# The last stage of a graph-attention layer moved into the attention's block, with the last tail cut into four tiles

## The chip, the cores and the metric

The kernel runs on one core of a Trainium2 chip. The metric is the device time of one execution in microseconds (us), from its start to its end. The profiler also records one execution instruction by instruction; its **span** reaches from the first to the last instruction and is a little shorter than that execution's own device time. The engines are PE (TensorE, matrix products), DVE (VectorE), ACT (ScalarE), POOL (GpSimd) and SP (SyncE, which here only starts transfers). Each runs its own list of instructions in the order in which it is written, and the engines meet only through semaphores.

## The reference

One layer of a graph network over n = 4096 nodes with 256 features, 8 heads of 32, and a feed-forward part of width 1024, all in fp32 (the masks apart):

```python
mask = adj.astype(jnp.float32) + jnp.eye(n)
q, k, v = (h @ Wq.T + bq), (h @ Wk.T + bk), (h @ Wv.T + bv)   # each as (n, 8, 32)
scores = einsum('nhd,mhd->hnm', q, k) / sqrt(32)
scores = where(mask[None] == 0, -1e9, scores)
attn = softmax(scores, axis=-1)
ctx = einsum('hnm,mhd->nhd', attn, v).reshape(n, 256)
h1 = layer_norm(h + ctx @ Wo.T + bo, ln1_g, ln1_b)
ff = relu(h1 @ W1.T + b1) @ W2.T + b2
out = layer_norm(h1 + ff, ln2_g, ln2_b)
```

## The kernel before, in words

All instructions are written out in Python, so their order on each engine is the order of the text. The program has two blocks, and a block ends with a barrier that all five engines must reach.

**First block: attention.** The work is cut into `UNITS` = 128 units; a unit is one head for a pair of query tiles (2 x 128 rows) against all 4096 keys. For a unit v, PE makes scores in the two wide banks `score_ps` (`score`, L643), DVE adds the mask and takes the row maximum (`mask_scores`, L784), ACT takes four exponentials of 2048 columns each (`exponent`, L757). Then PE turns the exponentials, 128 x 128 at a time, in 16 *fills* of four transposes (`turn`, L679). The fills go round four banks, `turn_ps`. Of the four fills of each quarter k, ACT copies 0, 1 and 3 to `turned_sb` (L745) and DVE copies fill 2 (L807). `weigh` (L695) multiplies the turned weights with the values, DVE copies the result out (`copy_ctx`, L828), PE turns it (`turn_sums`, L709), DVE adds the four parts (`add_tiles`, L838), and after each fourth unit `normalize` (L850) divides by the row sums and SP stores the rows to `ctx_rows` in DRAM (`store_pair`, L552). The parts of neighbouring units are interleaved: while unit v is turned, the scores of v + 1 are made. ACT's order for a unit is exponentials (0,0), (0,1), (1,0), then four copies, exponential (1,1), then eight copies. Unit 127 is the last; no scores are made beside it.

Near the end of this block SP already loads the weights, the biases, and blocks 0 and 1 of `ctx_rows` and of x. They lie in the place of the attention's keys, so these transfers wait until the scores of units 124 to 126 are made. At the block's end SP waits until the last rows of `ctx_rows` are stored; then comes the barrier (the branches of L136).

**Second block: the last stage.** Its tiles and its eight banks are allotted anew. It goes over `BLOCKS` = 8 blocks of 512 rows. For a block b: `turn_ctx` (PE, L966, 8 transposes), a copy to `ctx_t` by ACT (L1038), `project` (PE, L976, the product with Wo), the first normalization `ln1` (DVE, L1084 to L1123, with one square root by ACT, L1050), `turn_h1` (PE, L985), a copy to `h1_t` by ACT (L1045), `up` (PE, L995), a relu by ACT (L1067), `down` (PE, L1006), the second normalization `ln2` (DVE, the same lines), a store of 512 rows by SP (L924). PE's order is: blocks 0 and 1 up to `project`, `turn_h1(0)`, and then for each block `turn_ctx(b+1)`, `up(b)`, `project(b+1)`, `down(b)`, `turn_h1(b+1)`. One function, `norm`, serves both normalizations. It works on 512 rows at once, in four tiles of 128: for each half, bias and residual are added and the statistics taken; then follow the aggregation (`mean_var`, L1096), `var_eps` (L1098), centring and gain (L1102), the reciprocal of the root, four small steps that sharpen it (L1110 to L1119), and the last product and shift (L1123). After the last block nothing is left to lie beside its `ln2` and its store.

Of the kernel before, what the change touches and what calls it, by code (L numbers as in the profile page):

```python
# [5 lines left out]
def build_gnn_layer(nc, x, x_cols_dram, adj, Wq, bq, Wk, bk, Wv, bv, Wo, bo, W1, b1, W2, b2,  # L6
# [56 lines left out]
    with whole:  # L63
# [7 lines left out]
        with ExitStack() as shared:  # L71
# [9 lines left out]
            b1_cols = sb("b1_cols", [P, FB])  # L81
        sb, bank, sem = allocators(whole)
# [53 lines left out]
        with ExitStack() as stage:  # L136
# [380 lines left out]

            block = stage.enter_context(nc.Block())

            @block.sync  # L520
            def _(sp):
# [94 lines left out]
                for i in range(2):  # L616
                    sp.wait_ge(ctx_stored[i], 16 * TILES * GROUPS // 2)

# [7 lines left out]
            def _(pe):  # L626
# [88 lines left out]
                for v in range(UNITS + 1):  # L715
# [15 lines left out]
                    weigh(v)  # L731

            @block.scalar
            def _(act):
# [27 lines left out]
                for v in range(UNITS):  # L762
# [10 lines left out]
                    exponent(v + 1, 0, 0)  # L773

            @block.vector
            def _(dve):
# [78 lines left out]
                for v in range(UNITS + 2):  # L855
# [20 lines left out]
        with ExitStack() as stage:  # L876
            sb, bank, sem = allocators(stage)
            ctx_t = sb("ctx_t", [P, KB, BANK])
            h1 = [sb(f"h1_{i}", [P, SUB, D]) for i in range(2)]
            h1_t = [sb(f"h1_t{i}", [P, KB, BANK]) for i in range(2)]  # L880
            hidden = sb("hidden", [P, FB, BANK])
            pre = [sb(f"pre{i}", [P, SUB, D]) for i in range(2)]
            stats = [sb(f"stats{i}", [P, SUB, 6]) for i in range(2)]
            mean_var = [sb(f"mean_var{i}", [P, SUB, 2]) for i in range(2)]
            var_eps = [sb(f"var_eps{i}", [P, SUB]) for i in range(2)]
            idle = sb("idle", [P, 1])
            std = [sb(f"std{i}", [P, SUB]) for i in range(2)]
            std_inv = [sb(f"std_inv{i}", [P, SUB]) for i in range(2)]
            newton = [sb(f"newton{i}", [P, SUB]) for i in range(2)]
            final = [sb(f"final{i}", [P, SUB, D]) for i in range(2)]  # L890
            turn_ps = [bank(f"c_turn_ps{i}") for i in range(2)]
            wo_ps = [bank(f"wo_ps{i}") for i in range(2)]
            up_ps = [bank(f"up_ps{i}") for i in range(2)]
            down_ps = [bank(f"down_ps{i}") for i in range(2)]

            ctx_turned = sem("ctx_turned")
            ctx_copied = sem("ctx_copied_c")
            h1_turned = sem("h1_turned")
            h1_copied = sem("h1_copied")
            wo_done = sem("wo_done")  # L900
            wo_read = sem("wo_read")
            h1_ready = sem("h1_ready")
            up_done = sem("up_done")
            up_read = sem("up_read")
            down_done = sem("down_done")
            down_read = sem("down_read")
            ln_step = sem("ln_step")
            std_ready = sem("std_ready")
            final_ready = sem("final_ready")
            out_stored = [sem(f"out_stored{i}") for i in range(2)]  # L910
            PAIRS = BLOCKS // 2

            block = stage.enter_context(nc.Block())

            @block.sync
            def _(sp):
                def load(b, par):
                    sp.wait_ge(wo_read, 2 * b - 2)
                    sp.dma_start(ctx_in_sb[par][:, :, :], token_block(ctx_dram, b)).then_inc(ctx_in[par], 16)
                    sp.dma_start(x_in_sb[par][:, :, :], token_block(x, b)).then_inc(xr_in[par], 16)  # L920

                def store(b, par):
                    sp.wait_ge(final_ready, b + 1)
                    sp.dma_start(token_block(out, b), final[par][:, :, :]).then_inc(out_stored[par], 16)  # L924
# [256 lines left out]
```

## Time and profile before

| what | us |
|---|---|
| device time, median of 3 runs | 2281.05 |
| the 3 runs | 2280.06, 2281.05, 2284.98 |
| the profiled execution's own device time | 2282.16 |
| its span | 2280.3 |
| PE busy in the span | 2244.7 |
| ACT, DVE, POOL busy | 1923.8, 1863.3, 1009.8 |

How to read it: the profiled execution took 1.86 us more than its span, and stands 1.1 us above the median. PE is busy for 98% of the span. The attention fills about the first 1992 us of it, the last stage the rest.

### The profile page before, as it was taken

The page shows a single profiled execution, that of the slowest core. Times are in us where ns is not written, and L with a number is a line of the kernel's source. Part 1 is how long each engine was busy: PE and PEld are TensorE (multiplying, and loading weights), DVE is VectorE, ACT ScalarE, POOL GpSimd, SP SyncE. Part 2 cuts the span into 40 slices and gives each one's busy share as a digit, 9 for nine tenths or more (in the row PEclk, how much of TensorE's full clock was granted, in tenths as well). Part 3 has the DMA queues.
Part 4 walks back from the last instruction along what each step waited for, and adds up shares of the span by engine and source line. Part 5 has one row for each costly group of instructions (what it writes and reads, how often), then busy time and mean ns, then how long its engine had stood idle before and what let it go on. Part 6 is the DMA issues. An engine that isn't in the chain of part 4 may idle for free. (4 is left out here: it accounts for less than half of the span.)

```text
span 2280.3 us, 50408 instructions
## 1 busy us (share of the span) xinstructions
PE 2244.7 (98%) x19968; PEld 1766.3 (77%) x19968; DVE 1863.3 (82%) x3776; ACT 1923.8 (84%) x2724; POOL 1009.8 (44%) x592
## 2 busy tenths in 40 slices
PE   8999999999999999999999999999999999899997
PEld 4688888888888888888888888888888888667665
DVE  4788888988888888888888988888898888645544
ACT  4499999999999999999999999999999999822221
POOL 6175555555555555555555555555555551000000
PEclk9999999999999999999999999999999999999999
DMA  9632222222222222276222222222222220301110
GB/s 310 225 116 83 86 83 85 78 83 82 80 86 84 82 82 87 78 181 171 87 87 87 87 87 87 87 84 88 82 80 84 82 82 27 98 21 53 56 38 19
DMA packets 152279, 208.80 MB, mean 92 GB/s; under 512 B 16880, under 2 KB 77296, under 8 KB 151280
## 3 DMA queue, kind: packets, MB, share of 16 engines
q1 hardware_dynamic: 151120, 201.39, 29.7%
q0 software_dynamic: 928, 4.19, 0.5%
q8 instruction: 161, 2.64, 0.5%
q14 instruction: 70, 0.57, 0.1%
HBM read 178.26 MB, written 23.07 MB: 88 GB/s over the span
## 5 line engine op out<-in xcount | busy, mean ns | idle before, releaser
L118 POOL TENSOR_SCALAR mask<-adj_part 128x512 bf16<-128x512 int32 x504 | 967.5, 1925 | 877.9 <-DMA adj_part<-in_adj 679.9
L784 DVE CUSTOM_DVE_ANT_0 exps<-score_ps,mask 128x1024 f32<-128x1024 f32 x1024 | 1220.8, 1220 | 39.9 <-PE score_ps L643 26.9
L757 ACT ACTIVATE exps<-exps,neg_max 128x2048 f32<-128x2048 f32 x512 | 1020.4, 1997 | 3.3 <-DVE neg_max L795 3.3
L679 PEld LDWEIGHTS turn_ps<-ident,exps 128*128 128x128 f32 x8192 | 917.5, 140 | 54.4 <-ACT exps L757 2.3
L679 PE MATMUL turn_ps<-ident,exps 128*128 128x128 f32 x8192 | 956.8, 272 | 2.8 <-ACT turned_sb L745 2.5
L745 ACT ACTIVATE turned_sb<-turn_ps 128x512 f32<-128x512 f32 x1536 | 830.8, 597 | 77.5 <-PE turn_ps L679 65.9
L643 PE MATMUL score_ps<-k_stack,q_stack 128*128 128x512 f32 x2048 | 611.1, 420 | 1.5 <-DVE part_max L784 1.5
L695 PE MATMUL turn_ps<-turned_sb,v_sb 128*32 128x256 f32 x8192 | 468.6, 381 | 0.0
L643 PEld LDWEIGHTS score_ps<-k_stack,q_stack 128*128 128x128 f32 x2048 | 336.7, 189 | 117.0 <-issue 53.4
L695 PEld LDWEIGHTS turn_ps<-turned_sb,v_sb 128*32 128x32 f32 x8192 | 253.1, 110 | 175.3 <-issue 21.1
L807 DVE COPY turned_sb<-turn_ps 128x512 f32<-128x512 f32 x512 | 351.2, 686 | 7.5 <-PE turn_ps L679 7.5
L828 DVE COPY ctx_cols<-turn_ps 128x256 f32<-128x256 f32 x128 | 54.3, 425 | 173.8 <-PE turn_ps L695 173.8
L1006 PE MATMUL down_ps<-w_cols,hidden 128*128 128x256 f32 x512 | 112.0, 379 | 1.6 <-ACT hidden L1067 1.6
L995 PE MATMUL up_ps<-h_t,w_cols 128*128 128x512 f32 x256 | 112.0, 595 | 1.5 <-ACT h_t L1045 1.5
L1006 PEld LDWEIGHTS down_ps<-w_cols,hidden 128*128 128x128 f32 x512 | 97.1, 190 | 16.3 <-ACT hidden L1067 3.2
L1067 ACT ACTIVATE hidden<-up_ps,b_cols 128x512 f32<-128x512 f32 x64 | 44.0, 687 | 67.7 <-PE up_ps L995 67.7
L757 ACT ACTIVATION_READ_ACCUMULATOR exps<-exps,neg_max 128x1 f32 x512 | 98.0, 191 | 0.0
L995 PEld LDWEIGHTS up_ps<-h_t,w_cols 128*128 128x128 f32 x256 | 48.0, 190 | 60.0 <-issue 57.4
L784 DVE DVE_READ_ACCUMULATOR2_ANT part_max<- 128x1 f32 x1024 | 84.8, 83 | 0.0
L1045 ACT ACTIVATE h_t<-c_turn_ps 128x512 f32<-128x512 f32 x16 | 8.7, 595 | 81.4 <-PE c_turn_ps L985 81.4
L371 PE MATMUL turn_ps<-exps,w_cols 128*128 128x512 f32 x128 | 60.2, 624 | 9.8 <-DMA exps<-in_x_T 6.8
L1084 DVE TENSOR_TENSOR pre<-wo_ps,row_bo 128x256 f32<-128x256 f32 x32 | 12.0, 416 | 60.8 <-PE wo_ps L976 60.6
(57 smaller groups left out, 666.8 us busy)
## 6 DMA issues: line engine op xcount, KB each, us to landing
adj_part<-in_adj SPq DMA_DIRECT2D x496, 256.0 KB, 2.8
q_stack<-q_halves SPq DMA_DIRECT2D x256, 64.0 KB, 2.3
q_halves<-turned_sb SPq DMA_DIRECT2D x16, 512.0 KB, 4.7
k_stack<-k_halves SPq DMA_DIRECT2D x16, 512.0 KB, 8.5
exps<-in_x_T SPq DMA_DIRECT2D x8, 512.0 KB, 11.7
k_stack<-exps SPq DMA_DIRECT2D x32, 128.0 KB, 6.2
k_halves<-turned_sb SPq DMA_DIRECT2D x8, 512.0 KB, 5.3
ctx_rows<-ctx_rows_sb SPq DMA_DIRECT2D x64, 64.0 KB, 2.5
```

What stands on the lines that cost most here:

```text
L118: nc.gpsimd.tensor_scalar(mask[buf][:, c * CONV:(c + 1) * CONV], adj_part[c % 2][:, :], 0.0, MASKED, ALU.is_equal, ALU.mult).then_inc(adj_ ...
L371: last = nc.tensor.matmul(turn_ps[n % TURN_BANKS][:, :], w_cols[w][:, c, f * P:(f + 1) * P], x_cols[b][:, c, :], start=(c == 0), stop=(c = ...
L643: last = nc.tensor.matmul(score_ps[s][:, c * BANK:(c + 1) * BANK], q_stack[pair_buf + s][:, h, :], k_stack[h][:, k * WIDE + c * BANK:k * W ...
L679: last = nc.tensor.transpose(bank_of(v, FILLS * k + f)[:, j * P:(j + 1) * P], part[:, kt * P:(kt + 1) * P], ident[:, :])
L695: last = nc.tensor.matmul(bank_of(v, WEIGHED_FILL)[j * DK:(j + 1) * DK, 0:PAIRED * P], v_sb[:, head, c * SUB + j, :], turned_sb[c][:, j, : ...
L745: nc.scalar.activation(turned_sb[c][:, :, s, :], bank_of(v, FILLS * k + f)[:, :].rearrange("p (j n) -> p j n", j=SUB), ACT.Copy).then_inc( ...
L757: nc.scalar.activation(exps[s][:, cols], exps[s][:, cols], ACT.Exp, bias=neg_max[:, b, s:s + 1], scale=1.0, accum_out=half_sums[:, b, half ...
L784: nc.vector.tensor_tensor_reduce(out=exps[s][:, part_of(u, k)], in0=score_ps[s][:, :], in1=mask[u // GROUP % 2 * PAIRED + s][:, k * WIDE:( ...
L807: nc.vector.tensor_copy(turned_sb[c][:, :, s, :], bank_of(v, FILLS * k + BY_DVE)[:, :].rearrange("p (j n) -> p j n", j=SUB)).then_inc(dve_ ...
L828: nc.vector.tensor_copy(ctx_cols[:, :], bank_of(v, WEIGHED_FILL)[:, 0:PAIRED * P]).then_inc(ctx_copied, 1)
L995: last = nc.tensor.matmul(up_ps[m % 2][:, :], w1_cols[:, c, m * P:(m + 1) * P], h1_t[par][:, c, :], start=(c == 0), stop=(c == KB - 1))
L1006: last = nc.tensor.matmul(down_ps[k][:, s * D:(s + 1) * D], hidden[:, m, (2 * k + s) * P:(2 * k + s + 1) * P], w2_cols[:, m, :], start=(m ...
```

## The change

The second block is gone: what the engines did there is written as functions (`back_sync`, `back_tensor`, `back_scalar`, `back_vector`) that are called at the end of the same block, with no barrier between. The tiles of the last stage are allotted at the start beside the weights, in the place where the attention's keys, queries and masks lie later, and its banks are the attention's own: `wo_ps` and the bank of `turn_h1` are the four banks of `score_ps`, `up_ps` and `down_ps` the four of `turn_ps`. The loops over units stop before the last unit, and the last unit is written out, with block 0's `turn_ctx`, `project` and first normalization between its parts. Block 0's `ctx_t` is copied by DVE, no longer by ACT. In the last block `down_last` gives each of the four 128-row tiles a bank of its own, `ln2_last` normalizes tile after tile, and SP stores each tile by itself. `norm` is cut into `norm_half` and `norm_rest`, with the same instructions as before.

```diff
+            wo_ps = [score_ps[0][:, i * BANK:(i + 1) * BANK] for i in range(2)]
+            c_turn_ps = [score_ps[1][:, i * BANK:(i + 1) * BANK] for i in range(2)]
+            LAST = UNITS - 1
+            up_ps = [bank_of(LAST, WEIGHED_FILL - 2), bank_of(LAST, SUMS_FILL)]
+            down_ps = [bank_of(LAST, WEIGHED_FILL), bank_of(UNITS, SUMS_FILL)]
+
+            tail_ps = [down_ps[0], down_ps[1], up_ps[0], up_ps[1]]
...
+            def back_sync(sp):
...
+                store(BLOCKS - 2, 0)
+                for q in range(SUB):
+                    sp.wait_ge(tail_ready, q + 1)
+                    sp.dma_start(out[ds((BLOCKS - 1) * BANK + q * P, P), :],
+                                 final[1][:, q, :]).then_inc(out_stored[1], 16)
...
+                    pe.wait_ge(ctx_in[par], 8 * (b - par) + 16)
+                    if first:
+
+                        pe.wait_ge(masked, PASSES * UNITS)
...
+                def down_last(b):
+                    pe.wait_ge(up_read, FB * b + FB)
+                    pe.wait_ge(down_read, 2 * b)
+                    for q in range(SUB):
+                        for m in range(FB):
+                            last = nc.tensor.matmul(tail_ps[q][:, 0:D], hidden[:, m, q * P:(q + 1) * P],
+                                                    w2_cols[:, m, :], start=(m == 0), stop=(m == FB - 1))
+                        last.then_inc(tail_down, 1)
...
+            def back_vector(dve):
+                def ctx_copy(b):
+                    for c in range(KB):
+                        dve.wait_ge(c_ctx_turned, 2 * b + c + 1)
+                        if b > 0:
+                            dve.wait_ge(wo_done, 2 * b)
+                        nc.vector.tensor_copy(ctx_t[:, c, :], wo_ps[c][:, :]).then_inc(c_ctx_copied, 1)
...
+                def ln2_last(b, par):
...
+                    for q in range(SUB):
+                        last = nc.vector.tensor_tensor(pre[1][:, q, :], h1[par][:, q, :], rows_of["b2"][:, :], ALU.add)
+                    last.then_inc(ln_step, 1)
+                    dve.wait_ge(ln_step, ln2_before(b, True) + 1)
+                    for q in range(SUB):
+                        done = TAIL_STEPS * q
+                        x1, one = pre[1][:, q, :], slice(q, q + 1)
+                        dve.wait_ge(tail_down, q + 1)
+                        nc.vector.tensor_tensor(x1, tail_ps[q][:, 0:D], x1,
+                                                ALU.add).then_inc(tail_step, 1)
...
+                        dve.wait_ge(tail_root, q + 1)
+                        nc.vector.reciprocal(std_inv[1][:, one], std[1][:, one]).then_inc(tail_step, 1)
...
+                back_sync(sp)
...
-                for v in range(UNITS + 1):
+                for v in range(LAST):
...
+                turn_ctx, project, turn_h1, back_step = back_tensor(pe)
+                pe.wait_ge(wts_in, 48)
+                turn_ctx(0, 0, True)
+                turn(LAST, 0, 0, 1, 2, 3)
+                project(0)
+                turn(LAST, 1, 0, 1, 2, 3)
+                turn(LAST, 2, 0, 1, 2, 3)
+                turn(LAST, 3, 0, 1, 2, 3)
+                turn_sums(LAST)
+                weigh(LAST)
+                turn_ctx(1, 1, False)
+                project(1)
+                turn_h1(0, 0)
+                turn_sums(UNITS)
+                blockwise(pe, back_step)
...
+                ctx_copy, root, h1_copy, back_step = back_scalar(act)
+                act.wait_ge(rows_in, 16 * (len(row_names) + 1))
+                root(0, 0)
+                ctx_copy(1)
+                h1_copy(0, 0, True)
+                blockwise(act, back_step)
+                for q in range(SUB):
+                    act.wait_ge(tail_step, TAIL_STEPS * q + 4)
+                    nc.scalar.activation(std[1][:, q:q + 1], var_eps[1][:, q:q + 1], ACT.Sqrt).then_inc(tail_root, 1)
...
-                for v in range(UNITS + 2):
+                for v in range(LAST):
...
+                add_tiles(LAST - 2)
+                normalize(LAST - 2)
+                add_sums(LAST - 1)
+                invert_sums(LAST - 1)
+                copy_ctx(LAST - 1)
+                ctx_copy(0)
+                copy(LAST, 0)
+                copy(LAST, 1)
                 dve.wait_ge(rows_in, 16 * (len(row_names) + 1))
+                dve.wait_ge(xr_in[0], 16)
+                first_half(0)
+                copy(LAST, 2)
+                first_half(1)
+                copy(LAST, 3)
+                first_rest()
+                add_tiles(LAST - 1)
+                normalize(LAST - 1)
+                add_sums(LAST)
+                copy_ctx(LAST)
+                invert_sums(LAST)
+                add_tiles(LAST)
+                normalize(LAST)
+                blockwise(dve, back_step)
+                ln2_last(BLOCKS - 1, 1)
...
-        with ExitStack() as stage:
-            sb, bank, sem = allocators(stage)
...
-            block = stage.enter_context(nc.Block())
...
```

How the instructions stand now is shown at three places. The first is PE, from the start of the last unit (`exps` are its exponentials, `turned_sb` their turned copies). Before:

```order
L679 MATMUL turn_ps<-ident,exps 128x128 x64
L709 MATMUL turn_ps<-ident,ctx_cols 128x128 x2
L695 MATMUL turn_ps<-turned_sb,v_sb 32x256 x32
L709 MATMUL turn_ps<-ident,ctx_cols 128x128 x2
L136 UNCONDITIONAL_BRANCH
L955 UNCONDITIONAL_BRANCH
L966 MATMUL wo_ps<-ident,ctx_in_sb 128x128 x8
L976 MATMUL wo_ps<-wo_cols,ctx_t 128x256 x8
L966 MATMUL wo_ps<-ident,ctx_in_sb 128x128 x8
L976 MATMUL wo_ps<-wo_cols,ctx_t 128x256 x8
L985 MATMUL c_turn_ps<-ident,h_0 128x128 x8
L995 MATMUL up_ps<-h_t,w_cols 128x512 x16
```

Now, where `score_ps` stands for `wo_ps` and `c_turn_ps`, and `turn_ps` also for `up_ps`:

```order
L616 MATMUL score_ps<-ident,ctx_in_sb 128x128 x8
L1022 MATMUL turn_ps<-ident,exps 128x128 x16
L626 MATMUL score_ps<-wo_cols,ctx_t 128x256 x8
L1022 MATMUL turn_ps<-ident,exps 128x128 x48
L1052 MATMUL turn_ps<-ident,ctx_cols 128x128 x2
L1038 MATMUL turn_ps<-turned_sb,v_sb 32x256 x32
L616 MATMUL score_ps<-ident,ctx_in_sb 128x128 x8
L626 MATMUL score_ps<-wo_cols,ctx_t 128x256 x8
L635 MATMUL score_ps<-ident,h_0 128x128 x8
L1052 MATMUL turn_ps<-ident,ctx_cols 128x128 x2
L648 MATMUL turn_ps<-h_t,w_cols 128x512 x16
```

The branches are gone; block 0's eight transposes stand ahead of the unit's 64, and its projection behind the first 16 of them. The second place is DVE in the last unit. Before:

```order
L838 TENSOR_REDUCE ctx_rows_sb<-turn_ps 128x2x32
L815 TENSOR_TENSOR row_sum<-half_sums 128x2
L828 COPY ctx_cols<-turn_ps 128x256
L807 COPY turned_sb<-turn_ps 128x4x128
L822 RECIPROCAL inv_sum<-row_sum 128x2
L807 COPY turned_sb<-turn_ps 128x4x128 x3
L838 TENSOR_REDUCE ctx_rows_sb<-turn_ps 128x2x32
```

Now, from block 0's copies on:

```order
L732 COPY ctx_t<-score_ps 128x512 x2
L1177 COPY turned_sb<-turn_ps 128x4x128 x2
L737 TENSOR_TENSOR pre<-score_ps,row_bo 128x256 x2
L741 TENSOR_TENSOR pre<-pre,x_in_sb 128x512
L745 BN_STATS stats<-pre 128x6 x2
L1177 COPY turned_sb<-turn_ps 128x4x128
L737 TENSOR_TENSOR pre<-score_ps,row_bo 128x256 x2
L741 TENSOR_TENSOR pre<-pre,x_in_sb 128x512
L745 BN_STATS stats<-pre 128x6 x2
L1177 COPY turned_sb<-turn_ps 128x4x128
L748 MEMSET idle 128x1
```

One half of the normalization stands behind the second copy, the other behind the third, and the rest behind the fourth. The third place is the end of DVE's list, the second normalization of the last block. Before, from its aggregation on:

```order
L1096 BN_AGGR mean_var<-stats 128x2 x4
L1098 TENSOR_SCALAR var_eps<-mean_var 128x4
L1102 SCALAR_TENSOR_TENSOR pre<-pre,mean_var,row_g 128x256 x4
L1107 RECIPROCAL std_inv<-std 128x4
L1110 TENSOR_TENSOR newton<-std_inv 128x4
L1113 TENSOR_TENSOR newton<-newton,var_eps 128x4
L1116 TENSOR_SCALAR newton<-newton 128x4
L1119 TENSOR_TENSOR std_inv<-std_inv,newton 128x4
L1123 SCALAR_TENSOR_TENSOR final<-pre,std_inv,row_s 128x256 x4
```

Now, for the last tile; `std_inv`, `newton` and `var_eps` are columns of 128x1 there, and the eleven rows stand four times:

```order
L813 TENSOR_TENSOR pre<-turn_ps,pre 128x256
L816 BN_STATS stats<-pre 128x6
L818 BN_AGGR mean_var<-stats 128x2
L820 TENSOR_SCALAR var_eps<-mean_var 128x1
L822 SCALAR_TENSOR_TENSOR pre<-pre,mean_var,row_g 128x256
L826 RECIPROCAL std_inv<-std 128x1
L828 TENSOR_TENSOR newton<-std_inv 128x1
L831 TENSOR_TENSOR newton<-newton,var_eps 128x1
L834 TENSOR_SCALAR newton<-newton 128x1
L837 TENSOR_TENSOR std_inv<-std_inv,newton 128x1
L840 SCALAR_TENSOR_TENSOR final<-pre,std_inv,row_s 128x256
```

What stood once for all four tiles stands once for each. The sum with the residual has moved: `h1` and the bias b2 are added ahead of the last product, in four instructions of L806.


## Rows read from the trace of the kernel before

**Rows 1.** The page: the line above its first part.

```profile
span 2280.3 us, 50408 instructions
```

**Rows 2.** The chain of work that ended last, in order of time, last stage: start, length, what.

```profile
2013.23 14.02 PE up_ps L995 x32
...
2042.96 0.87 PE wo_ps L966 x8
...
2057.70 3.45 PE wo_ps L976 x16
...
2240.98 14.02 PE up_ps L995 x32
...
2255.76 14.10 PE down_ps L1006 x64
```

**Rows 3.** Busy time by stretch, last column but two the granted clock: last unit, first projection.

```profile
1976.00:1991.60 15.60, 12.28 (x137) 9.30 (x132) 4.22 (x10) 11.04 (x18) 0.00 (x0) 1.00 0.01 2
...
1997.40:2003.70 6.30, 6.22 (x16) 4.75 (x16) 2.23 (x6) 0.00 (x0) 0.00 (x0) 0.59 0.00 0
```

**Rows 4.** Timeline of the last unit: start, length, engine, line, operation; in brackets idle before.

```profile
1976.15 0.66 PE L679 MATMUL turn_ps<-ident,exps 128*128 128x128 f32 x4
...
1978.90 2.04 ACT L745 ACTIVATE turned_sb<-turn_ps 128x512 f32<-128x512 f32 x4
...
1980.81 2.02 ACT L757 ACTIVATE exps<-exps,neg_max 128x2048 f32<-128x2048 f32 x1
...
1983.55 3.25 PE L679 MATMUL turn_ps<-ident,exps 128*128 128x128 f32 x28 [1.57 <-ACT turned_sb L745]
...
1984.65 0.69 DVE L807 COPY turned_sb<-turn_ps 128x512 f32<-128x512 f32 x1 [2.81 <-PE turn_ps L679]
...
1986.94 3.66 PE L695 MATMUL turn_ps<-turned_sb,v_sb 128*32 128x256 f32 x64
```

**Rows 5.** Timeline between the last unit and the last stage.

```profile
1992.54 0.81 SPq L552 DMA_DIRECT2D ctx_rows<-ctx_rows_sb  x2
...
1995.22 1.51 PE L966 MATMUL wo_ps<-ident,ctx_in_sb 128*128 128x128 f32 x8 [3.63 <-PEq L136]
...
1997.42 6.22 PE L976 MATMUL wo_ps<-wo_cols,ctx_t 128*128 128x256 f32 x16 [0.69 <-ACT ctx_t L1038]
```

**Rows 6.** Timeline of the first normalization and of block 1's projection.

```profile
2005.31 1.07 PE L966 MATMUL wo_ps<-ident,ctx_in_sb 128*128 128x128 f32 x8 [1.67 <-DVE pre L1088]
...
2005.99 0.18 DVE L1096 BATCH_NORM_AGGREGATE mean_var<-stats 128x2 f32<-128x6 f32 x1
...
2006.40 0.17 DVE L1098 TENSOR_SCALAR var_eps<-mean_var 128x4 f32<-128x4 f32 x1
...
2007.12 1.28 ACT L1050 ACT_TABLE_LOAD   x1
...
2007.16 3.72 PE L976 MATMUL wo_ps<-wo_cols,ctx_t 128*128 128x256 f32 x16 [0.79 <-ACT ctx_t L1038]
...
2008.42 0.21 ACT L1050 ACTIVATE std<-var_eps 128x4 f32<-128x4 f32 x1
...
2011.40 1.09 PE L985 MATMUL c_turn_ps<-ident,h 128*128 128x128 f32 x8 [0.52 <-DVE h L1123]
```

**Rows 7.** Timeline of DVE behind the last matrix product.

```profile
2269.88 0.76 DVE L1084 TENSOR_TENSOR pre<-down_ps,row_b 128x256 f32<-128x256 f32 x2 [4.54 <-PE down_ps L1006]
...
2271.39 0.75 DVE L1092 BATCH_NORM_STATS2 stats<-pre 128x6 f32<-128x256 f32 x2
...
2274.26 0.17 DVE L1107 RECIPROCAL std_inv<-std 128x4 f32<-128x4 f32 x1
...
2275.26 1.67 DVE L1123 SCALAR_TENSOR_TENSOR final<-pre,std_inv,row_s 128x256 f32<-128x256 f32 x4
```

**Rows 8.** Transfers in 2274:2281 (first row) and 1992:1996: KB each, median us to landing.

```profile
out_h<-final SPq DMA_DIRECT2D x1, 512.0 KB, 2.9
...
ctx_rows<-ctx_rows_sb SPq DMA_DIRECT2D x2, 64.0 KB, 1.6
```

More of the change, by code:

```diff
@@ L81, in build_gnn_layer @@
             b1_cols = sb("b1_cols", [P, FB])
+            ctx_t = sb("ctx_t", [P, KB, BANK])
+            h1 = [sb(f"h1_{i}", [P, SUB, D]) for i in range(2)]
+            h1_t = [sb(f"h1_t{i}", [P, KB, BANK]) for i in range(2)]
+            hidden = sb("hidden", [P, FB, BANK])
+            pre = [sb(f"pre{i}", [P, SUB, D]) for i in range(2)]
+            stats = [sb(f"stats{i}", [P, SUB, 6]) for i in range(2)]
+            mean_var = [sb(f"mean_var{i}", [P, SUB, 2]) for i in range(2)]
+            var_eps = [sb(f"var_eps{i}", [P, SUB]) for i in range(2)]
+            idle = sb("idle", [P, 1])
+            std = [sb(f"std{i}", [P, SUB]) for i in range(2)]
+            std_inv = [sb(f"std_inv{i}", [P, SUB]) for i in range(2)]
+            newton = [sb(f"newton{i}", [P, SUB]) for i in range(2)]
+            final = [sb(f"final{i}", [P, SUB, D]) for i in range(2)]
         sb, bank, sem = allocators(whole)
@@ new lines, in build_gnn_layer @@
+            down_read = sem("down_read")
+            ln_step = sem("ln_step")
+            std_ready = sem("std_ready")
+            final_ready = sem("final_ready")
+            tail_down = sem("tail_down")
+            tail_step = sem("tail_step")
+            tail_root = sem("tail_root")
+            tail_ready = sem("tail_ready")
+            TAIL_STEPS = 10
+            out_stored = [sem(f"out_stored{i}") for i in range(2)]
+            wo_ps = [score_ps[0][:, i * BANK:(i + 1) * BANK] for i in range(2)]
@@ new lines, in back_scalar, with h1_copy, root, step @@
+            def back_scalar(act):
+                def ctx_copy(b):
+                    for c in range(KB):
+                        act.wait_ge(c_ctx_turned, 2 * b + c + 1)
+                        act.wait_ge(wo_done, 2 * b)
+                        nc.scalar.activation(ctx_t[:, c, :], wo_ps[c][:, :], ACT.Copy).then_inc(c_ctx_copied, 1)
+                def h1_copy(b, par, early):
+                    for c in range(KB):
+                        act.wait_ge(h1_turned, 2 * b + c + 1)
+                        if not early:
+                            act.wait_ge(up_done, FB * (b - 1))
+                        nc.scalar.activation(h1_t[par][:, c, :], c_turn_ps[c][:, :], ACT.Copy).then_inc(h1_copied, 1)
+                def root(w, before):
+                    act.wait_ge(ln_step, before + 11)
+                    nc.scalar.activation(std[w][:, :], var_eps[w][:, :], ACT.Sqrt).then_inc(std_ready, 1)
+                def step(b, par, first, last):
+                    if not (first or last):
+                        ctx_copy(b + 1)
+                    for m in range(FB):
+                        if m == 2 and not first:
+                            root(1, ln2_before(b - 1, False))
+                        act.wait_ge(up_done, FB * b + m + 1)
+                        if not first:
+                            act.wait_ge(down_done, 2 * b)
+                        nc.scalar.activation(hidden[:, m, :], up_ps[m % 2][:, :], ACT.Relu,
+                                             bias=b1_cols[:, m:m + 1]).then_inc(up_read, 1)
+                    if not last:
+                        root(0, ln1_before(b + 1))
+                        h1_copy(b + 1, 1 - par, first)
+                return ctx_copy, root, h1_copy, step
```

433 lines of the change are left out of this document (201 added, 232 removed).

## The prediction

> **What bounds the kernel now.** I read the page first: a span of 2280.3 us [rows 1], with PE busy for nearly all of it. So only those stretches matter in which PE has nothing to do, or waits for a chain through other engines. The chain that ended last shows where they are. From the first `up` at 2013.23 to the last at 2240.98 it stays on PE: 227.75 us for seven blocks, 32.5 us each [rows 2]. The change leaves PE's work in this stretch as it is. Two stretches are left: from the last unit to 2013.23, and from the end of the last `down` at 2255.76 + 14.10 = 2269.86 [rows 2] to the end.
>
> In the first, the timeline shows the last unit begin on PE at 1976.15 and end with `weigh` at 1986.94 + 3.66 = 1990.60 [rows 4]. The last rows go out at 1992.54, and only behind the barrier, at 1995.22, does PE begin with block 0 [rows 5]. From there it walks down a chain, transposes, copy, projection, normalization, in which one engine works at a time. The projection takes 6.22 us [rows 5], where the same sixteen matrix instructions take 3.45 us in the chain of the steady blocks [rows 2]. The granted clock there is 0.59 of 2.4 GHz on the mean, so mostly the lower level of 1.2 GHz, after an idle stretch of 3.63 us, while it was 1.00 in the last unit, with PE busy for 12.28 of 15.60 us [rows 3, 5]. In the second stretch DVE alone works, from 2269.88 to 2275.26 + 1.67 = 2276.93 [rows 7]; then one transfer of 512 KB has to land.
>
> **The change, part one: start of the last stage.** I follow PE's new order. Ahead of the unit's transposes stand block 0's eight, 0.87 us [rows 2]: 1977.02. The unit's transposes run at 3.25 / 28 = 0.116 us each [rows 4]; sixteen take 1.86 us: 1978.88. Then comes `project(0)`. Its input, `ctx_t`, is copied by DVE in two copies of 0.69 us [rows 4], the first from 1976.15 + 0.66 (four transposes until their reader may start, [rows 4]), so ready at 1978.2: covered by the sixteen transposes. If that cover were gone, each us by which `ctx_t` is late would be a us on PE. The projection takes 3.45 us: 1982.33.
>
> Here the change costs something. Behind the projection stands the first fill of the second quarter, which ACT copies as the fourth of four copies, and behind it on ACT stands the last exponential, for which half of the following fills wait. Before, the fourth copy began at 1978.90 + 3/4 of (1980.81 - 1978.90) = 1980.33 [rows 4]. Now the fill is readable at 1982.33 + 0.66 = 1982.99. So the last exponential is **2.66 us** late, and I let all that follows in the unit shift by this: turning to 1989.61, `weigh` to 1993.26. DVE does not add to it. Half a normalization is 0.76 + 0.75 us and the sum between them, from 2269.88 to 2271.39 + 0.75 = 2.26 us [rows 7]. Its first half lies between copies of the second and third fill and is done by about 1986.9, before the third copy's old time 1984.65 [rows 4] plus 2.66 = 1987.31. The second half ends at 1987.31 + 0.69 + 2.26 = 1990.26, so the fourth copy ends at 1990.95. It is needed by the last eighth of `weigh`, at 1989.61 + 7/8 of 3.66 = 1992.81. That leaves 1.9 us.
>
> Then block 1. From its transposes to its projection took 2007.16 - 2005.31 = 1.85 us [rows 6], copies by ACT included: the projection starts at 1995.11. ACT has to be free for these copies from about 1994.0. It first loads a table and takes the root, now without cover by block 0's copies: the rest of the normalization starts at 1990.95, `var_eps` is ready 2006.40 + 0.17 - 2005.99 = 0.58 us later [rows 6], the load takes 2008.42 - 2007.12 = 1.30 us and the root 0.21 [rows 6], so 1993.04: in time by 0.9 us. The projection takes 3.45 us: 1998.56. h1 comes 2011.40 - 2008.42 = 2.98 us after the root's start [rows 6], at about 1995.8, so `turn_h1(0)` no longer waits for it. From `turn_h1(0)` to `up(0)` took 2013.23 - 2011.40 = 1.83 us [rows 2, 6]: `up(0)` starts at 2000.39, where it started at 2013.23. **Gain 12.8 us.**
>
> The Trainium skill ("ScalarE: Activation LUTs", section "What ACT_TABLE_LOAD costs") speaks against moving the load onto this path: a switch costs the load of about 1.28 us and a drain of about 1.38 us. The trace agrees with the load (1.28 us) and shows no drain of that size between it and the root, which starts 1.30 us after the load's start [rows 6]. By the page the root would be ready some 1.4 us later than by the row, past the 0.9 us of slack, and the gain would be an estimated 12.3 us.
>
> What else is moved costs nothing that PE sees. Unit 127's last `turn_sums` stands behind `turn_h1(0)` on PE, and the last `add_tiles` and `normalize` behind it on DVE, so SP stores the last rows at about 2001, later than at 1992.54 [rows 5]. Behind this store SP's queue holds the loads of block 2, which PE needs only after `down(0)`, 28 us later. Also queued behind `add_tiles` is block 1's first normalization. It starts about 9 us earlier than before, and PE needs it after `down(0)` too. Nothing on POOL's queue moves.
>
> **Part two: the tail.** PE's last product is still 32 matrix calls in 14.10 us, now 3.52 us for each tile in turn. For one tile DVE needs, with half the time of two and a quarter of four [rows 7], and the single aggregation and `var_eps` [rows 6]: the sum with `h1` 0.38, statistics 0.375, aggregation 0.18, `var_eps` 0.17, ACT's root 0.21 (the centring of 0.42 lies beside `var_eps`' end and the root), from the reciprocal to the last product 2275.26 - 2274.26 = 1.00, last product 0.42. That is 2.74; with 0.2 allowed for the hand-overs between them, 2.94 us. It is less than 3.52, so no tile waits for the one before it, and only the fourth tile's 2.94 us stand behind PE, in place of 2276.93 - 2269.86 = 7.07. **Gain 4.1 us.** The four sums of `h1` and b2 lie beside `up(7)`.
>
> Last, the store that ends the span is 128 KB. No row has this size. 64 KB landed after 1.6 us and 512 KB after 2.9 [rows 8]: these are the bounds, and by bytes between them 1.8 us. **Gain 1.1 us** (0 to 1.3). The three stores before it start 3.5 us apart, and each is landed before the next.
>
> **Sum.** 12.8 + 4.1 + 1.1 = 18.0 us. The profiled execution took 2282.16 us for its span of 2280.3 [rows 1], so it would take 2264.2. It stands 1.1 us above the median of the runs shown (2281.05) and by their mean (2282.03); from the median it would be 2263.0. I take 2263.5.
>
> **The rivals.** *Half clock in the last unit.* If the new waits let the granted clock fall there, as they did behind the barrier, both projections take 6.22 instead of 3.45 us [rows 2, 5]: 5.5 us less gain, 2269. Against it: PE gets 0.87 + 3.45 us more work in the last unit, while that grows by 2.66, so its busy share rises from 79% to 91%, and at 79% the clock was 1.00 [rows 3].
>
> *Slower.* The same mechanism, but lasting into the last stage. 3.45 us of work become 6.22 at the lower clock, 0.8 us lost for each us of work. The gain of 18 us is eaten after 22 us of work at this level, and with 28 us, most of one block (32.5), the kernel is 0.2% slower, 2286. For it: the clock has fallen once in this place [rows 3]. Against it: block 1's projection, 10 us after the fall, took 3.72 us again [rows 6], so the fall was short.
>
> *Better.* The unit's 2.66 us are lost because the projection is counted whole. Were part of it hidden in waits that PE had anyway (1.57 us in [rows 4]) and the tail shorter by the hand-overs, the gain would be up to 21 us: 2260.5.
>
> *No change of note.* The gain of the start is given back when the last stage takes 2.6 us more per block, because its banks are now parts of the attention's, and a reader holds a bank that PE wants. Against it: the same pairs of banks alternate, with the same waits. 2281.
>
> **Chances.** The forecast (2260.5 to 2267) 0.70, half clock or another loss of this size (2267 to 2275) 0.15, better 0.08, no change 0.03, slower 0.04. What a measurement of this kernel can tell from no change is about 0.2%, 4.6 us: so faster 0.93, same 0.03, slower 0.04. The range, 2260 to 2269, takes in the bounds of the store, the first rival's 5.5 us, and 2 us of the 5 by which the runs shown differ; it leaves out the far part of each case.
>
> **What would show it.** Right: no branch between the units and the last stage; a gap of about 2.7 us on ACT between the third and fourth copy of the last unit; `weigh` ending at about 1993.3; `up(0)` at about 2000.4; 32.5 us per block after that; DVE's end about 3 us behind PE's; four stores, the last landing in about 1.8 us. Wrong: a granted clock under 1 between 1976 and 2030; `project(0)` waiting for `ctx_t`; the root later than block 1's transposes; tiles of the tail that queue on DVE behind each other.

## The result: 0.9921 of the time before, and the profile after

The changed kernel takes 2265.07 us (median of 4 runs, 2262.88 to 2266.31), the kernel before in its runs beside it 2282.98 us (4 runs, 2280.06 to 2284.98). The ratio is 0.9921, with a 95% interval of 0.9909 to 0.9933: faster by 17.9 us. The profiled execution took 2262.88 us, its span 2260.8 us.

First the timeline of the changed kernel, from the start of the last unit (the eight transposes of block 0 at 1974.79) to the first `up`. The columns are start, length, engine, line, operation, and in brackets the idle time before it and what ended that.

```profile
1974.79 1.09 PE L616 MATMUL score_ps<-ident,ctx_in_sb 128*128 128x128 f32 x8
...
1977.46 3.62 PE L626 MATMUL score_ps<-wo_cols,ctx_t 128*128 128x256 f32 x16
1977.54 1.55 ACT L1105 ACTIVATE turned_sb<-turn_ps 128x512 f32<-128x512 f32 x3
...
1981.56 0.60 ACT L1105 ACTIVATE turned_sb<-turn_ps 128x512 f32<-128x512 f32 x1 [2.47 <-PE turn_ps L1022]
1982.05 2.00 ACT L1117 ACTIVATE exps<-exps,neg_max 128x2048 f32<-128x2048 f32 x1
...
1988.16 3.66 PE L1038 MATMUL turn_ps<-turned_sb,v_sb 128*32 128x256 f32 x64
1988.65 0.67 DVE L1177 COPY turned_sb<-turn_ps 128x512 f32<-128x512 f32 x1
...
1989.90 1.28 ACT L708 ACT_TABLE_LOAD   x1 [1.26 <-DVE var_eps L752]
1991.20 0.21 ACT L708 ACTIVATE std<-var_eps 128x4 f32<-128x4 f32 x1
...
1991.75 1.09 PE L616 MATMUL score_ps<-ident,ctx_in_sb 128*128 128x128 f32 x8
...
1992.44 1.09 ACT L696 ACTIVATE ctx_t<-score_ps 128x512 f32<-128x512 f32 x2 [1.04 <-PE score_ps L616]
1993.58 3.72 PE L626 MATMUL score_ps<-wo_cols,ctx_t 128*128 128x256 f32 x16 [0.74 <-ACT ctx_t L696]
...
1998.91 4.56 PE L648 MATMUL turn_ps<-h_t,w_cols 128*128 128x512 f32 x10 [0.52 <-ACT h_t L703]
```

From the unit's start S to the first `up` it is now 1998.91 - 1974.79 = **24.12 us**; before it was 2013.23 - 1976.15 = 37.08 [rows 2, 4]. The price that was forecast stands in the middle: ACT waits 2.47 us for its fourth copy, behind the projection, and `weigh` ends at S + 17.03 instead of S + 14.45 [rows 4].

The granted clock of these stretches (last column but two; 1.00 is TensorE's full clock of 2.4 GHz), which was 0.59 at the first projection before [rows 3]:

```profile
1974.80:1991.80 17.00, 15.50 (x159) 13.06 (x155) 10.97 (x29) 12.47 (x20) 0.00 (x0) 1.00 0.01 1
1991.80:1998.90 7.10, 5.86 (x37) 4.92 (x34) 3.42 (x14) 2.17 (x4) 0.00 (x0) 1.00 0.01 2
```

The chain that ended last, first and last `up` and the last product:

```profile
1998.91 14.02 PE turn_ps L648 x32
...
2226.68 14.02 PE turn_ps L648 x32
2241.46 14.10 PE turn_ps L672 x64
```

From `up` to `up` it is 227.77 us, and was 227.75 [rows 2]. PE ends at 2255.56. The timeline of what follows, the last tile's first and last steps and its root:

```profile
2255.57 0.42 DVE L813 TENSOR_TENSOR pre<-turn_ps,pre 128x256 f32<-128x256 f32 x1 [0.40 <-PE turn_ps L672]
...
2256.90 0.20 ACT L1143 ACTIVATE std<-var_eps 128x1 f32<-128x1 f32 x1 [3.25 <-DVE var_eps L820]
...
2258.14 0.48 DVE L840 SCALAR_TENSOR_TENSOR final<-pre,std_inv,row_s 128x256 f32<-128x256 f32 x1
```

And the last stores in the view of the transfers:

```profile
out_h<-final SPq DMA_DIRECT2D x4, 128.0 KB, 1.7
```

DVE ends 2258.62 - 2255.56 = **3.06 us** behind PE (7.07 before), and the span ends 2260.8 - 2258.62 = **2.2 us** behind DVE (2280.3 - 2276.93 = 3.4 before). The bracket of 0.40 at the last tile says that DVE waited for PE, not for its own tile before.

The three parts are 12.96 + 4.01 + 1.19 = 18.2 us. The two spans differ by 19.5; the other 1.36 us is the unit's start, 1974.79 against 1976.15. It is not the change's: the changed kernel run again starts its unit at 1975.96 (first experiment below).

### The profile page after: what moved, and what is told of

The parts are those of the page before. It is cut to its first block, busy times and chain, and to the rows that moved or that the text cites. A ratio compares the mean times of both kernels' runs of the same rounds, so it can differ in the third digit from the quotient of the medians.

```text
span 2260.8 us, 50422 instructions
## 1 busy us (share of the span) xinstructions
PE 2241.0 (99%) x19968; PEld 1765.6 (78%) x19968; DVE 1867.9 (83%) x3797; ACT 1923.2 (85%) x2725; POOL 1008.9 (45%) x592
## 4 chain that ended last, share of the span: by engine, by line
PE 97%; DMA 1%; ACT 1%; DVE 0%; issue 0%; SPq 0%; ACTq 0%
PE turn_ps L1022 39%; PE score_ps L986 22%; PE turn_ps L1038 20%; PE turn_ps L648 5%; PE turn_ps L662 4%; PE turn_ps L384 2%; PE score_ps L626 1%; PE turn_ps L1052 1%; DMA k_halves<-turned_sb 1%; PE turn_ps L397 1%; PE turn_ps L672 1%; ACT k_stack L435 0%; PE score_ps L616 0%; DMA exps<-in_x_T 0%; PE score_ps L635 0%; ACT turned_sb L429 0%
## 5 line engine op out<-in xcount | busy, mean ns | idle before, releaser
L648 PE MATMUL turn_ps<-h_t,w_cols 128*128 128x512 f32 x256 | 112.0, 596 | 1.3 <-ACT h_t L703 1.3
L719 ACT ACTIVATE hidden<-turn_ps,b_cols 128x512 f32<-128x512 f32 x64 | 44.0, 687 | 67.7 <-PE turn_ps L648 67.7
L662 PE MATMUL turn_ps<-w_cols,hidden 128*128 128x256 f32 x448 | 97.9, 380 | 0.8 <-ACT hidden L719 0.8
L662 PEld LDWEIGHTS turn_ps<-w_cols,hidden 128*128 128x128 f32 x448 | 85.2, 190 | 13.0 <-ACT hidden L719 1.6
L648 PEld LDWEIGHTS turn_ps<-h_t,w_cols 128*128 128x128 f32 x256 | 48.1, 190 | 59.7 <-issue 57.3
L703 ACT ACTIVATE h_t<-score_ps 128x512 f32<-128x512 f32 x16 | 8.7, 597 | 82.2 <-PE score_ps L635 82.2
L1208 DVE TENSOR_REDUCE ctx_rows_sb<-turn_ps 128x64 f32<-128x256 f32 x128 | 53.7, 419 | 3.5 <-PE turn_ps L1052 3.5
```

Source lines behind the costliest of these rows:

```text
L648: last = nc.tensor.matmul(up_ps[m % 2][:, :], w1_cols[:, c, m * P:(m + 1) * P], h1_t[par][:, c, :], start=(c == 0), stop=(c == KB - 1))
L662: last = nc.tensor.matmul(down_ps[k][:, s * D:(s + 1) * D], hidden[:, m, (2 * k + s) * P:(2 * k + s + 1) * P], w2_cols[:, m, :], start=(m ...
```

## The experiments

Two lengths are read from each trace: from S, PE's first instruction in the last unit or beside it, to the first `up` (37.08 before, 24.12 after), and what lies behind PE's end. Where no ratio is given, the variant was executed once, and only its trace is read.

**The changed kernel again.** No edit.

> The changed kernel itself, beside its variant. Theory: 24.1 us from the unit's start to the first up, 3.06 us from PE's end to DVE's end and 2.2 us from there to the span's end, as in its first profile, whatever the whole span is: what differs between its executions lies ahead of the last unit. Rival: the parts differ from run to run by as much as the whole does (3 us). The ratio to the kernel before should be 0.992.

Ratio 0.9910 (0.9894 to 0.9927). Its timeline, S and the first `up`:

```profile
1975.96 1.09 PE L616 MATMUL score_ps<-ident,ctx_in_sb 128*128 128x128 f32 x8
...
2000.08 3.27 PE L648 MATMUL turn_ps<-h_t,w_cols 128*128 128x512 f32 x7 [0.52 <-ACT h_t L703]
```

Again 24.12 us, to the hundredth; DVE ends 3.06 us behind PE and the span 2.2 us behind DVE. S itself moved by 1.17 us between two executions of one kernel. Two variants below that leave this part alone have 24.13 us. So where the granted clock stays at 1.00, lengths from S tell tenths of a microsecond apart, while single executions of one kernel differ by 3 us and more.

What moves S begins in the first 60 us. The kernel before takes 10.52 us there for twenty of PE's projection products, and so does the changed kernel run again:

```profile
48.90 10.52 PE L371 MATMUL turn_ps<-exps,w_cols 128*128 128x512 f32 x20 [2.91 <-DVE turned_sb L456]
...
48.48 10.52 PE L384 MATMUL turn_ps<-exps,w_cols 128*128 128x512 f32 x20 [2.92 <-DVE turned_sb L469]
```

In the first profile of the changed kernel they took 8.82 us, at a granted clock of 1.00 (0.84 in the kernel before) and after a wait of 2.09 us. So this difference lies between executions and not between the kernels.

**The tail alone**, in the kernel before (`down_last`, `ln2_last`, four roots, four stores as in the change).

```diff
...
+            tail_ps = [down_ps[0], down_ps[1], up_ps[0], up_ps[1]]
...
-                    down(b, first)
+                    if last:
+                        down_last(b)
+                    else:
+                        down(b, first)
...
-                ln2(BLOCKS - 1, 1, False, True)
+                ln2_last(BLOCKS - 1, 1)
...
```

> The kernel before with the tail alone: last block by tiles, each with its bank, root and store; the barrier and the last stage's own block stay. Theory: the two parts of the change don't touch each other, so this gives the tail's 4.0 us on DVE and 1.2 us of the store, 5.2 us: a ratio of 0.9977. Rival: the tail gains only because the banks and tiles lie elsewhere in the changed kernel: then nothing, 1.000.

Ratio 0.9983 (0.9974 to 0.9992), which holds the 0.9977. In its trace PE ends at 2274.27, DVE at 2277.34, the span at 2279.5: 3.07 and 2.2 us, as in the changed kernel. The tail's 5.2 us don't need the rest.

This trace shows one thing more. Its start of the last stage is that of the kernel before, unedited, but S to `up` is 37.97 us and not 37.08:

```profile
1979.68 0.66 PE L679 MATMUL turn_ps<-ident,exps 128*128 128x128 f32 x4
...
2001.38 6.70 PE L985 MATMUL wo_ps<-wo_cols,ctx_t 128*128 128x256 f32 x16 [0.69 <-ACT ctx_t L1059]
...
2017.65 14.00 PE L1004 MATMUL up_ps<-h_t,w_cols 128*128 128x512 f32 x32 [0.74 <-ACT h_t L1066]
```

The projection took 6.70 us at a granted clock of 0.55, where it took 6.22 at 0.59, and the transposes ahead of it 1.94 us instead of 1.51. So where the clock falls, a length from S differs by up to 0.9 us between executions, and what is measured against the 37.08 below is known no better than that.

**The stage alone**, the changed kernel with the old tail.

```diff
-                ln2_last(BLOCKS - 1, 1)
+                ln2(BLOCKS - 1, 1, False, True)
```

(and `down`, one root and one store for the last block).

> The changed kernel with the tail undone: the last block normalized as a whole and stored by one transfer. Theory: the move into the attention's block alone is worth 12.9 us: a ratio of 0.9943. Rival: half of the gain or more is the tail: 0.997.

Ratio 0.9939 (0.9927 to 0.9952). S to `up` is 24.13 us; behind PE stand 7.07 us of DVE and 3.4 us of store. The parts add.

**One store for the last block**, in the changed kernel.

```diff
-                for q in range(SUB):
-                    sp.wait_ge(tail_ready, q + 1)
-                    sp.dma_start(out[ds((BLOCKS - 1) * BANK + q * P, P), :],
-                                 final[1][:, q, :]).then_inc(out_stored[1], 16)
+                sp.wait_ge(tail_ready, SUB)
+                sp.dma_start(token_block(out, BLOCKS - 1), final[1][:, :, :]).then_inc(out_stored[1], 16)
...
```

> The changed kernel, with the last block stored by one transfer of 512 KB when its fourth tile is ready, instead of four of 128 KB. Theory: only the last tile's transfer stands behind DVE, so the four stores save 1.2 us: the span ends 3.4 us after DVE's last instruction instead of 2.2. Rival: what follows DVE is a fixed time of a store whatever its size, and the end stays at 2.2 us.

DVE ends at 2259.63 and the span at 2263.0: 3.4 us. The transfers' view has the 512 KB at 2.9 us to landing, against 1.7 us for 128 KB. The rival falls; the four stores are worth 1.2 us.

**No barrier, but no overlap.** Block 0 comes after the last unit, in the order of the kernel before.

```diff
-                turn_ctx(0, 0, True)
                 turn(LAST, 0, 0, 1, 2, 3)
-                project(0)
...
                 weigh(LAST)
+                turn_sums(UNITS)
+                turn_ctx(0, 0, True)
+                project(0)
                 turn_ctx(1, 1, False)
...
-                turn_sums(UNITS)
```

(on DVE the four copies, the last sums and `normalize` come first, then block 0's copies and normalization; on ACT block 1's copies come ahead of the root).

> The changed kernel with the barrier gone but the overlap undone: block 0's transposes, projection and first normalization come after the last unit, in the order of the kernel before (with the last unit's last sums turned ahead of them); the tail stays. Theory: of the 13.0 us at the start about 5.7 come from the barrier, its wait for the store and the clock that falls behind it, and about 7.3 from laying block 0 beside the last unit. So from the unit's start to the first up about 31.4 us (37.08 before, 24.12 in the changed kernel), and a ratio of 0.9952. Rival: the barrier is nearly all of it, 25 us and 0.992; or nearly nothing, 36 us and 0.997.

Ratio 0.9964 (0.9951 to 0.9976). The timeline:

```profile
1977.62 0.66 PE L1022 MATMUL turn_ps<-ident,exps 128*128 128x128 f32 x4
...
1995.23 5.41 PE L626 MATMUL score_ps<-wo_cols,ctx_t 128*128 128x256 f32 x16 [1.30 <-DVE ctx_t L732]
...
2002.84 1.06 PE L616 MATMUL score_ps<-ident,ctx_in_sb 128*128 128x128 f32 x8 [2.20 <-DVE pre L741]
2004.69 3.72 PE L626 MATMUL score_ps<-wo_cols,ctx_t 128*128 128x256 f32 x16 [0.79 <-ACT ctx_t L696]
...
2010.75 14.00 PE L648 MATMUL turn_ps<-h_t,w_cols 128*128 128x512 f32 x32 [0.74 <-ACT h_t L703]
```

33.13 us, 1.7 more than expected. That is the projection, 5.41 us in place of 3.72: the granted clock was 0.69 there, though no barrier stood ahead of it. So the barrier, with the store that it waits for, is worth 37.08 - 33.13 = 3.95 us (4.8 against the 37.97) and the overlap 33.13 - 24.12 = 9.0. The edit is not quite the barrier alone: DVE copies block 0's `ctx_t` here, and PE waits 1.30 us for it, where it waited 0.69 us for ACT's copies.

**PE kept busy at the barrier**, in the kernel before.

```diff
+                for i in range(28):
+                    nc.tensor.transpose(bank_of(UNITS - 1, 15)[:, i % SUB * P:(i % SUB + 1) * P], ident[:, :],
+                                        ident[:, :])
```

> The kernel before, with 28 transposes that nobody reads (about 3.25 us) on PE between the last unit and the barrier; nothing else is changed. Theory: block 0's transposes and projection ran at the lower clock there because PE had nothing to do for 3.63 us. Then the granted clock stays at 1.00 through this stretch, the projection takes 3.7 instead of 6.22 us, and from the unit's start to the first up it takes about 34.1 us instead of 37.08. Rival: the first projection is slow for another reason (a copy or a transfer beside it): then it still takes about 6.2 us and nothing is gained.

```profile
1979.48 0.66 PE L679 MATMUL turn_ps<-ident,exps 128*128 128x128 f32 x4
...
1994.75 3.22 PE L733 MATMUL turn_ps<-ident 128*128 128x128 f32 x28
1998.55 1.07 PE L969 MATMUL wo_ps<-ident,ctx_in_sb 128*128 128x128 f32 x8 [0.58 <-PEq L136]
2000.36 3.72 PE L979 MATMUL wo_ps<-wo_cols,ctx_t 128*128 128x256 f32 x16 [0.74 <-ACT ctx_t L1041]
2006.28 1.11 PE L969 MATMUL wo_ps<-ident,ctx_in_sb 128*128 128x128 f32 x8 [2.21 <-DVE pre L1091]
2008.13 6.60 PE L979 MATMUL wo_ps<-wo_cols,ctx_t 128*128 128x256 f32 x16 [0.74 <-ACT ctx_t L1041]
...
2016.34 14.00 PE L998 MATMUL up_ps<-h_t,w_cols 128*128 128x512 f32 x32 [0.74 <-ACT h_t L1048]
```

The timeline has both halves of an answer. Block 0's projection takes 3.72 us: the clock was the cause of its 6.22. But S to `up` is 36.86 us, only 0.2 less, since block 1's projection now takes 6.60 us. By stretch, the clock stays at 1.00 and then falls to 0.56 in the next waits of the chain:

```profile
1998.50:2004.20 5.70, 4.79 (x24) 3.82 (x24) 1.65 (x4) 1.08 (x2) 0.00 (x0) 1.00 0.00 0
2004.20:2008.10 3.90, 1.11 (x8) 0.86 (x8) 3.75 (x15) 1.09 (x3) 0.00 (x0) 0.88 0.15 35
2008.10:2014.80 6.70, 6.67 (x19) 5.39 (x20) 5.76 (x18) 1.49 (x2) 0.00 (x0) 0.56 0.41 138
```

So the theory was right on the cause and wrong on the place: the fall was put off, not prevented.

**The chain's wait filled too.** In addition, 18 such transposes behind block 0's projection:

```diff
                 project(0)
+                for i in range(18):
+                    nc.tensor.transpose(down_ps[0][:, i % SUB * P:(i % SUB + 1) * P], ident[:, :], ident[:, :])
                 turn_ctx(1, 1, False)
```

> The kernel before, with 28 transposes that nobody reads on PE ahead of the barrier, and 18 more (2.1 us) behind block 0's projection, where PE waited 2.21 us for DVE. Theory: in the run with the first 28 alone the clock fell later, in the next waits of the chain, and block 1's projection took 6.60 us in place of block 0's; with both stretches filled it stays at 1.00, both projections take 3.7 us, and from the unit's start to the first up it takes 34.0 us instead of 37.08. So the clock's share of the change's gain would be 3 us. Rival: the fall comes still later or at another place, and the time stays near 36.9 us.

```profile
1976.77 0.66 PE L679 MATMUL turn_ps<-ident,exps 128*128 128x128 f32 x4
...
1997.65 3.72 PE L979 MATMUL wo_ps<-wo_cols,ctx_t 128*128 128x256 f32 x16 [0.74 <-ACT ctx_t L1043]
...
2005.43 3.72 PE L979 MATMUL wo_ps<-wo_cols,ctx_t 128*128 128x256 f32 x16 [0.79 <-ACT ctx_t L1043]
...
2011.49 8.85 PE L998 MATMUL up_ps<-h_t,w_cols 128*128 128x512 f32 x20 [0.74 <-ACT h_t L1050]
```

34.72 us in this timeline: both projections at the higher level, and S to `up` 2.4 us shorter than before. It is 0.7 more than expected, since in the run with the first 28 alone the reduced stretch had also hidden a wait: `turn_h1` now waits 0.51 us for DVE again. The clock's share of the change's 13 us is thus about 2.4 us, or 3.3 against the 37.97 of the tail's run.

**The normalization's halves behind the copies.** In the changed kernel, on DVE:

```diff
-                first_half(0)
                 copy(LAST, 2)
-                first_half(1)
                 copy(LAST, 3)
+                first_half(0)
+                first_half(1)
                 first_rest()
```

> The changed kernel, with both halves of block 0's first normalization behind DVE's last copy of the unit instead of between its copies. Theory: the halves' 4.5 us on DVE then delay the root, and ACT, which takes the root before it copies block 1's ctx_t, makes block 1's projection wait; but 2.3 us of it lies beside waits, so the first up starts about 2.2 us later after the unit's start, 26.3 instead of 24.12 us. Rival A: h1 has slack, so nothing is lost, 24.1. Rival B: the halves are on the path in full, 28.6.

```profile
1974.53 1.09 PE L616 MATMUL score_ps<-ident,ctx_in_sb 128*128 128x128 f32 x8
...
1995.61 5.23 PE L626 MATMUL score_ps<-wo_cols,ctx_t 128*128 128x256 f32 x16 [2.80 <-ACT ctx_t L696]
...
2002.45 14.00 PE L648 MATMUL turn_ps<-h_t,w_cols 128*128 128x512 f32 x32 [0.52 <-ACT h_t L703]
```

27.92 us, between the theory's 26.3 and rival B's 28.6. The timeline parts it: block 1's projection waits 2.80 us instead of 0.74, which is nearly the theory's 2.2 us (2.06, and 0.2 more ahead of its transposes, where PE waits for DVE's halves), and then runs 5.23 us instead of 3.72, with a granted clock of 0.70. Laying the halves amid the copies is worth 3.8 us, 1.5 of them by the clock.

**The projection one fill later.** In the changed kernel, on PE:

```diff
-                project(0)
-                turn(LAST, 1, 0, 1, 2, 3)
+                turn(LAST, 1, 0)
+                project(0)
+                turn(LAST, 1, 1, 2, 3)
```

> Block 0's projection moves one fill back: PE turns the first fill of the second quarter of the last unit before it, not after it. Theory: in the changed kernel the unit lasts 2.6 us longer because this fill, the one that ACT copies ahead of its last exponential, stands behind the 3.45 us projection. Then ACT's fourth copy is no longer late (gap before it about 0 instead of 2.47 us), and what is left of the delay is PE's own work: from the unit's first PE instruction to the end of weigh about 16.2 us instead of 17.03, and to the first up about 23.2 instead of 24.12. Rival: the delay comes from DVE's two halves of the normalization between its copies; then the unit is as long as in the changed kernel, 17.0 us.

```profile
1974.47 1.09 PE L616 MATMUL score_ps<-ident,ctx_in_sb 128*128 128x128 f32 x8
...
1977.22 2.04 ACT L1106 ACTIVATE turned_sb<-turn_ps 128x512 f32<-128x512 f32 x4
...
1977.85 0.66 PE L1022 MATMUL turn_ps<-ident,exps 128*128 128x128 f32 x4 [0.54 <-ACT turned_sb L1106]
1986.38 1.09 PE L1022 MATMUL turn_ps<-ident,exps 128*128 128x128 f32 x8 [0.49 <-DVE turned_sb L1178]
...
1998.38 14.00 PE L648 MATMUL turn_ps<-h_t,w_cols 128*128 128x512 f32 x32 [0.52 <-ACT h_t L703]
```

23.91 us: 0.2 less than the changed kernel, not 0.9. ACT's four copies now follow each other without the gap of 2.47 us, as the theory said: the projection's place was what delayed the fourth. But `weigh` ends at S + 16.82, not 16.2: two waits have come up in place of the one removed: 0.54 us for ACT's first copy, since the fill now comes before its bank is free, and 0.49 us for DVE's third copy, which stands behind a half of the normalization. So the theory names what is late first, and the rival what is late next.

**In addition to this, block 1's transposes ahead of `weigh`**, with ACT's copies of them ahead of the root.

```diff
                 turn_sums(LAST)
-                weigh(LAST)
                 turn_ctx(1, 1, False)
+                weigh(LAST)
                 project(1)
...
-                root(0, 0)
                 ctx_copy(1)
+                root(0, 0)
```

> The changed kernel with the projection of block 0 one fill later, block 1's transposes ahead of the last unit's weigh instead of behind it, and ACT's copies of them ahead of the root. Theory: 0.9 us for the first and 1.0 us for the second, since block 1's projection then follows weigh without waiting for ACT's copies: the first up 22.2 us after the unit's start instead of 24.12, and a ratio to the kernel before of 0.9913, too near to the changed kernel's 0.9921 for the times to tell them apart. Rival: the root behind the copies makes h1 late and the gain of the second is lost: 23.2 us.

S to `up` is 23.31 us, not the theory's 22.2; ratio 0.9920 (0.9907 to 0.9934). PE waits again 0.49 us for DVE's third copy, and ACT 0.89 us for the fill behind it. The rival had the length, 23.2 us, but not the reason: h1 is ready in time, and PE does not wait for it.

**In addition to both, the normalization's first half ahead of DVE's second copy:**

```diff
-                copy(LAST, 1)
                 dve.wait_ge(rows_in, 16 * (len(row_names) + 1))
                 dve.wait_ge(xr_in[0], 16)
                 first_half(0)
+                copy(LAST, 1)
                 copy(LAST, 2)
```

> The variant with the later projection and the earlier transposes of block 1, and on DVE the first half of the normalization ahead of the copy of the second quarter instead of behind it. That variant took 23.31 us from the last unit's start to the first up (24.12 in the changed kernel), with a wait of 0.49 us of PE for DVE's third copy. Theory: with the projection moved, DVE's halves are what PE waits for next, and DVE had been idle for 5.3 us ahead of its second copy; with the half there, the wait is gone and PE runs through: 22.4 us. Rival: ACT's copies are next, and the time stays at 23.3 us. The ratio to the kernel before should be about 0.9913.

```profile
1977.62 1.09 PE L616 MATMUL score_ps<-ident,ctx_in_sb 128*128 128x128 f32 x8
...
1984.95 4.97 PE L1022 MATMUL turn_ps<-ident,exps 128*128 128x128 f32 x44
...
1999.92 3.27 PE L648 MATMUL turn_ps<-h_t,w_cols 128*128 128x512 f32 x7 [0.52 <-ACT h_t L703]
```

22.30 us, as the theory had it: the 44 transposes behind the projection run through without a wait. Ratio 0.9904 (0.9889 to 0.9919), 2260.85 us against 2263.44 for the changed kernel beside it. By the lengths from S it beats the changed kernel by 1.8 us; the intervals of the two ratios overlap.

## Why the prediction was right, point by point

- **The sum.** 18.0 us were forecast and 17.9 measured between the medians. That the two agree to 0.1 us is partly luck: the interval of the ratio reaches from 15 to 21 us. The parts below are the better test. The time of 2265.07 lies inside the range, 1.6 us above the number. That number was made from the profiled execution and a median of three; the runs beside the result put the kernel before at 2282.98, which the sum would have taken to 2265.0.
- **Start of the last stage.** Forecast 12.8, measured 12.96 (13.85 against the 37.97 us of the tail's run). The step that cost something, the last exponential 2.66 us late, measured 2.58 at `weigh`'s end. That the projection's place causes it is shown by the run that moved it one fill back, where ACT's gap is gone; but the gain there was 0.2 us and not the whole: the slack that I gave DVE (1.9 us at the last eighth of `weigh`; 2.0 measured) is the slack of its fourth copy only while PE is late. Its third copy is the next limit, as the run with DVE reordered shows.
- **The table load.** 1.28 us, and the root 1.30 us after its start, as the row had it. ACT then waited 1.04 us for PE, so the forecast slack of 0.9 us was there. In the last variant the load follows a copy by 0.03 us (1991.79 to 1991.82) and the root starts at 1993.11, 1.29 us later. The drain of about 1.38 us that the Trainium skill ("ScalarE: Activation LUTs", section "What ACT_TABLE_LOAD costs") adds appears in neither, and the measurement decides.
- **The tail.** Forecast 2.94 us behind PE, measured 3.06; a tile takes less than PE's 3.52, and DVE waited for PE at each.
- **The store.** By bytes between 1.6 and 2.9 us I took 1.8; 128 KB landed in 1.7. Gain 1.2 where 1.1 was forecast.
- **The rivals of the clock.** In the changed kernel's profile the granted clock was 1.00 from 1976 to 2030, so neither came; PE was busy for 15.50 of the last unit's 17.00 us, the 91% that was forecast. But such a fall was near: with the halves of the normalization moved behind the copies, or block 0 in sequence, the clock fell and cost 1.5 to 1.7 us. And my reading of its cause was too simple. I put the fall down to the 3.63 us of idle time at the barrier; with that filled, it fell where PE never waited longer than 2.21 us, in a stretch in which it worked for 1.11 of 3.90 us.
- **What the prediction did not part.** Of the 13.0 us, 3.95 go with the barrier while the order stays, and 9.0 come from the overlap. The clock's 2.4 us are not a third sum beside them: without the barrier but in sequence the clock still falls and costs 1.7 us, which come back only with the overlap.

## What to carry to other kernels

Before a barrier is removed, look at what lies behind it: here the serial chain behind it was worth twice the barrier, and only work of another stage laid into its waits, engine by engine, got that back. Insert such work behind the instruction that another engine needs for its longest step, not ahead of it, and then look which engine is late next: the move alone gave 0.2 us here. And measure changes of a microsecond as lengths between two events in the trace, from a point ahead of the change to one behind it. Here they repeat to 0.01 us where the granted clock stays at 1.00, while the whole time moves by 3 us and more. Where the clock falls they differ by up to 0.9 us, so there one trace is too few.

## What the runs showed of the hardware that was not expected

Filling one idle stretch of PE with transposes that nobody reads did not keep the clock up; it moved the fall, at about the same price, to the next stretch in which PE worked in short pieces (0.59 at block 0's projection without, 0.56 at block 1's with). Only with both filled did it stay (3.72 us for both projections). So the lower level came here with no wait of PE longer than 2.21 us ahead of it, and in the run in sequence with none longer than 1.57 us since the last unit began. But a wait of this length does not always bring it: in that same run PE waited 2.20 us ahead of block 1's transposes, worked for 1.06, and the projection behind them took 3.72 us at a granted clock of 1.00. What decides between the two, no run here shows.
